# Fused attention and feed-forward layer: value groups over seven passes, two key tiles of the last head pair made in its own pass, second exponential bound for its last bank

## The edit

The 48 value groups of pairs 1 to 3 stand in one list, and passes 0 to 6 take 7, 7, 8, 7, 7, 8 and 4 of them; what a bank reads of the values is waited for by bank. Key tiles 6 and 7 of pass 7 are made in pass 7 itself. The bound of pass 7 is first formed without them and serves banks 0 to 2; the norms of half of its keys are formed again with tiles 6 and 7, and a second bound, in the other `cbias`, serves bank 3. A period in which a group was just ended takes no further piece, and `LIGHT` names the periods of each pass that take a single piece. The loads of the last weights of the output projection, and of the second half of the residual tiles, are issued from the filler queue in pass 7.

```diff
@@ -254,6 +254,7 @@
         pp_free = [0, 0]
         pp_turn = [0]
         opened = [None]
+        midway = [False]
 
         def next_pp():
             if opened[0] is not None:
@@ -262,7 +263,7 @@
             return pp_turn[0] % 2
 
         k_ready, q_ready, v_ready, c_ready = {}, {}, {}, {}
-        v_done = {0: 2 * NTS}
+        v_done, v_seen = {0: 2 * NTS}, {}
 
         def k_group(p, ts):
             i = next_pp()
@@ -363,6 +364,7 @@
                 if c == NCH - 1:
                     opened[0] = new
                 if c % 4 == 3:
+                    midway[0] = (c < NCH - 1)
                     yield PIECE
 
         def k_begin(p, ts):
@@ -410,22 +412,24 @@
         act_c = [0]
         e8_free = [0]
 
-        def squares(p, part):
+        def squares(p, part, halves=(0, 1)):
             src = (kbuf[p % 2][:, 0:2048], kbuf[p % 2][:, 2048:4096], qbuf[p % 2][:, :])[part]
             wait(dve, s_dve, max(k_ready[p], q_ready.get(p, 0)))
             wait(dve, s_pe, sq_free[0])
-            for h in range(2):
+            for h in halves:
                 s_dve.inc(dve.tensor_mul(sq[:, h * 1024:(h + 1) * 1024],
                                          src[:, h * 1024:(h + 1) * 1024],
                                          src[:, h * 1024:(h + 1) * 1024]))
             sq_at[0] = s_dve.n
 
-        def norms(p, part):
+        def norms(p, part, slices=(0, 1, 2, 3)):
+
             i = next_pp()
             wait(pe, s_dve, max(pp_free[i], sq_at[0], preset))
             for j in range(4):
                 mm = pe.matmul(pp[i][32 * j:32 * j + 32, :], onesb[:, :],
-                               sq[:, j * 512:(j + 1) * 512], start=True, stop=True)
+                               sq[:, slices[j] * 512:(slices[j] + 1) * 512],
+                               start=True, stop=True)
             s_pe.inc(mm)
             sq_free[0] = s_pe.n
             wait(dve, s_pe, s_pe.n)
@@ -461,8 +465,10 @@
             wait(act, s_act, s_act.n)
             act_c[0] = s_act.inc(act.activation(kq[:, 0:2], kq[:, 2:4], AF.Exp, scale=0.5))
             wait(dve, s_act, s_act.n)
-            c_ready[p] = s_dve.inc(dve.scalar_tensor_tensor(
-                cbias[p % 2][:, 0:1], kq[:, 0:1], -1.0, kq[:, 1:2],
+
+            again = p in c_ready
+            c_ready["all" if again else p] = s_dve.inc(dve.scalar_tensor_tensor(
+                cbias[(p + again) % 2][:, 0:1], kq[:, 0:1], -1.0, kq[:, 1:2],
                 op0=ALU.mult, op1=ALU.mult))
 
         pending = []
@@ -492,28 +498,30 @@
                 pending.append((tick[0] + 1 + every * k, lambda t=t, n=s_pe.n: x1_load(t, n)))
             pending.sort(key=lambda e: e[0])
 
+
+        VALUES = [7, 7, 8, 7, 7, 8, 4]
+        v_list = [(v, ts, h) for v in range(1, NPASS // 2) for ts in range(NTS) for h in range(2)]
+
         def filler(p):
 
 
 
             n = p + 1
-            v = (p + 2) // 2
-            groups = []
-            if 2 * v < NPASS:
-                lo = 0 if p % 2 == 0 else NTS // 2
-                groups = [(v, ts, h) for ts in range(lo, lo + NTS // 2) for h in range(2)]
+            last = n == NPASS - 1
 
             def some_values(count):
                 for _ in range(count):
-                    if groups:
-                        yield from v_begin(*groups.pop(0))
-
-            yield from k_begin(n, 0)
-            if p % 2 == 0 and 0 < p and v < NPASS // 2:
-
-                wait(pool, s_pe, s_pe.n)
-                load_wv(v)
-            for ts in (1, 2, 3):
+                    if v_list and v_left[0] > 0:
+                        v_left[0] -= 1
+                        v, ts, h = v_list.pop(0)
+                        yield from v_begin(v, ts, h)
+                        if (ts, h) == (0, 0) and v == 2:
+
+                            wait(pool, s_pe, s_pe.n)
+                            load_wv(3)
+
+            v_left = [VALUES[p]]
+            for ts in (0, 1, 2, 3):
                 yield from k_begin(n, ts)
             yield from q_begin(n, 0)
             squares(n, 0)
@@ -521,28 +529,27 @@
             norms(n, 0)
             yield LAST
             yield from k_begin(n, 4)
-            if n == NPASS - 1:
+            if last:
                 x_done(range(0, 4), 5)
-            for ts in (5, 6, 7):
-                yield from k_begin(n, ts)
+            yield from k_begin(n, 5)
+            if not last:
+                yield from k_begin(n, 6)
+                yield from k_begin(n, 7)
             yield from q_begin(n, 2)
-            squares(n, 1)
+            if last:
+                squares(n, 1, (0,))
+            else:
+                squares(n, 1)
             yield from q_begin(n, 3)
-            norms(n, 1)
+            norms(n, 1, (0, 1, 0, 1) if last else (0, 1, 2, 3))
             yield LAST
-            if groups:
-                yield from some_values(1)
-            else:
-                yield from turn_on(None)
+            yield from some_values(1)
             squares(n, 2)
-            if n == NPASS - 1:
-
-                x_done(range(4, 8), 8)
             if n + 2 < NPASS:
                 wait(pool, s_pe, s_pe.n)
                 load_wk(n + 2)
                 load_wq(n + 2)
-            yield from some_values(2)
+            yield from some_values(2 if not last else 1)
             norms(n, 2)
             spread(n)
             yield LAST
@@ -551,7 +558,26 @@
             yield LAST
             yield from some_values(1)
             roots(n)
-            yield from some_values(3)
+            yield from some_values(8)
+            if last:
+
+                yield from k_begin(n, 6)
+                wait(pool, s_pe, s_pe.n)
+                for piece in (6, 7, 1):
+                    wo_load(piece)
+                yield from k_begin(n, 7)
+                yield from turn_on(None)
+                wait(pool, s_pe, s_pe.n)
+                wo_load(0)
+                squares(n, 1, (1,))
+                x_done(range(4, 8), 5)
+                yield LAST
+                norms(n, 1, (2, 3, 2, 3))
+                spread(n)
+                yield LAST
+                gather_max(n)
+                yield LAST
+                roots(n)
 
         def fillers():
             for p in range(NPASS - 1):
@@ -582,10 +608,11 @@
 
         def fill(pieces_now):
 
+
             for _ in range(pieces_now):
                 if next(work, None) != PIECE:
                     return False
-            return True
+            return midway[0]
 
         norms(0, 2)
         squares(0, 1)
@@ -595,6 +622,8 @@
         spread(0)
         for _ in v_group(0, NTS - 1, 1):
             pass
+        wait(pool, s_pe, s_pe.n)
+        load_wv(2)
         gather_max(0)
         roots(0)
 
@@ -606,7 +635,8 @@
                 for n, (segs, mask) in enumerate(bs):
                     plan.append(dict(p=p, g=g, unit=p * NBANK + g, segs=segs, mask=mask,
                                      first=(n == 0), last=(n == len(bs) - 1),
-                                     opens=(g == 0 and n == 0)))
+                                     opens=(g == 0 and n == 0),
+                                     late=(p == NPASS - 1 and g == NBANK - 1)))
         exp_at = {}
         pt_at = {}
         pv_at = {}
@@ -620,7 +650,7 @@
             kt, qt = kbuf[p % 2], qbuf[p % 2]
             if j >= 2:
                 wait(pe, s_act, exp_at[j - 2])
-            if s["opens"]:
+            if s["opens"] or s["late"] and s["first"]:
                 wait(pe, s_dve, max(k_ready[p], q_ready[p]))
             for kb, q0, w, so in s["segs"]:
                 for h in range(2):
@@ -633,8 +663,10 @@
             wait(act, s_pe, s_pe.n)
             if s["opens"]:
                 wait(act, s_dve, c_ready[p])
+            if s["late"] and s["first"]:
+                wait(act, s_dve, c_ready["all"])
             exp_at[j] = s_act.inc(act.activation(pt[j % NPT][:, :], buf[:, :], AF.Exp,
-                                                 bias=cbias[p % 2][:, 0:1]))
+                                                 bias=cbias[(p + s["late"]) % 2][:, 0:1]))
             pt_at[j] = (s_act, s_act.n)
 
         def masks(j):
@@ -666,10 +698,13 @@
                 wait(pe, pt_at[j][0], pt_at[j][1])
                 if s["first"]:
                     wait(pe, s_dve, evac_at[0])
-                if s["opens"]:
-                    while v_done[p // 2] < 2 * NTS:
+                if s["opens"] or s["mask"]:
+
+                    while v_done.get(p // 2, 0) < 4 * (s["g"] + 1):
                         next(work)
-                    wait(pe, s_dve, v_ready[p // 2])
+                    if v_seen.get(p // 2, 0) < v_ready[p // 2]:
+                        v_seen[p // 2] = v_ready[p // 2]
+                        wait(pe, s_dve, v_ready[p // 2])
             for kb, q0, w, so in s["segs"]:
                 for half in range(2):
                     h = half ^ turn_of_heads
@@ -831,6 +866,8 @@
                 return
```

(14 more changed lines are left out.)

## The computation

```python
def reference(x, Wq, Wk, Wv, Wo, w_gate, w_up, w_down):
    # attn: Q, K, V = heads of x @ W.T; causal softmax(Q K^T / 8) V; then @ Wo.T
    x = layernorm(x + attn(x, Wq, Wk, Wv, Wo))
    wg, wu, wd = w_gate / 127, w_up / 127, w_down / 127
    x = layernorm(x + (silu(x @ wg.T) * (x @ wu.T)) @ wd.T)
    return x
```

## Baseline

| | us |
|---|---|
| timed runs of the kernel before | 1306.36, 1448.77 (median), 1481.3 |
| the profiled execution, its own time | 1305.8 |
| its span on the slowest core | 1304.8 |
| spans of the eight cores | 1295.9 to 1304.8 |
| TensorE matmuls busy | 1248.8 (96%) |
| ScalarE busy | 706.6 (54%) |
| VectorE busy | 446.8 (34%) |
| GpSimd busy | 182.8 (14%) |
| chain that ended last | TensorE 87%, ScalarE 5%, DMA 3%, issue 2%, VectorE 2% |

### Profiler output for the unedited kernel

How to read it: one execution, slowest core, us unless ns; L and a number is a source line. 1 busy time by engine, 2 the same in 40 slices (tenths; PEclk the granted TensorE clock), 3 DMA queues, 4 the chain that set the end, 5 groups by cost and what they waited for, 6 DMA issues and landing times.

```text
span 1304.8 us, 26451 instructions; the slowest of 8 cores (1295.9 to 1304.8 us)
## 1 busy us (share of the span) xinstructions
PE 1248.8 (96%) x9968; PEld 676.3 (52%) x9968; DVE 446.8 (34%) x807; ACT 706.6 (54%) x792; POOL 182.8 (14%) x258
## 2 busy tenths in 40 slices
PE   4989999999999999999988999999999999999997
PEld 2645756656657566565444544444444444444443
DVE  1444243343443334424242575212221222132123
ACT  0058878888788898888998755111112211301123
POOL 2002112122021111211323010210011011101100
PEclk9999999999999999999998999999999999999999
DMA  9922323323233232223673023850245134504512
GB/s 151 165 38 50 58 51 59 59 58 59 42 66 58 50 66 43 50 47 61 138 178 99 10 74 121 284 158 19 81 148 157 67 108 150 163 31 132 159 49 112
DMA packets 39447, 119.83 MB, mean 92 GB/s; under 512 B 13344, under 2 KB 13344, under 8 KB 37152
## 3 DMA queue, kind: packets, MB, share of 16 engines
q0 software_dynamic: 24672, 100.68, 32.7%
q1 hardware_dynamic: 14656, 17.47, 4.2%
HBM read 145.13 MB, written 27.39 MB: 132 GB/s over the span
## 4 chain that ended last, share of the span: by engine, by line
PE 87%; ACT 5%; DMA 3%; issue 2%; DVE 2%; POOL 0%; DVEq 0%; ACTq 0%; POOLq 0%
PE pp L354 20%; PE ops L678 16%; PE dps L1130 13%; PE gps L1076 13%; PE ups L1070 13%; PE sps L628 9%; ACT pt L636 5%; DMA xb<-xP 3%; PE dps L975 3%; PE pp L312 1%; PE tps L1001 0%; PE pp L273 0%; DVE pt L656 0%; PE pp L291 0%; DVE sq L418 0%
## 5 line engine op out<-in xcount | busy, mean ns | idle before, releaser
L636 ACT ACTIVATE pt<-sps,cbias 128x1024 bf16<-128x1024 f32 x544 | 571.5, 1118 | 92.8 <-PE sps L628 87.0
L678 PE MATMUL ops<-pt,vbuf 64*65 64x512 bf16 (+3 forms) x2560 | 331.0, 346 | 7.3 <-DVE pt L656 4.1
L1082 ACT ACTIVATE sgb<-gps 128x512 bf16<-128x512 f32 x96 | 57.3, 597 | 369.5 <-PE gps L1076 369.5
L628 PE MATMUL sps<-qbuf,kbuf 64*128 64x512 bf16 (+3 forms) x1280 | 220.6, 347 | 12.3 <-ACT pt L636 11.2
L678 PEld LDWEIGHTS ops<-pt,vbuf 64*65 64x65 bf16 x2560 | 153.3, 108 | 91.0 <-issue 26.3
L354 PE MATMUL pp<-xb,wkq 64*128 64x512 bf16 x1344 | 187.5, 379 | 4.1 <-DVE kbuf L370 2.5
L1070 PE MATMUL ups<-x1T,wgu 128*128 128x512 bf16 x768 | 181.4, 379 | 0.0
L1076 PE MATMUL gps<-x1T,wgu 128*128 128x512 bf16 x768 | 181.4, 379 | 0.0
L1130 PE MATMUL dps<-wd,hbuf 128*128 128x512 bf16 x768 | 166.4, 379 | 0.0
L1085 DVE SCALAR_TENSOR_TENSOR hbuf<-ups,sgb 128x512 bf16<-128x512 f32 x96 | 66.4, 692 | 260.7 <-ACT sgb L1082 260.7
L720 POOL TENSOR_TENSOR ofm<-ostg,lb 64x512 bf16<-64x512 f32 x64 | 82.2, 1284 | 365.0 <-DMA lb<-linvd 362.6
(11 more groups left out here) (71 smaller groups left out, 604.9 us busy)
## 6 DMA issues: line engine op xcount, KB each, us to landing
wgu<-wgub POOLq DMA_DIRECT2D x96, 512.0 KB, 3.8
wgub<-wguP POOLq DMA_DIRECT2D x24, 512.0 KB, 5.8
xb<-xP POOLq DMA_DIRECT2D x8, 1024.0 KB, 36.8
lb<-linvd SPq DMA_DIRECT2D x32, 256.0 KB, 3.6
x<-xtok POOLq DMA_DIRECT2D x16, 512.0 KB, 5.8
yout<-x SPq DMA_DIRECT2D x15, 512.0 KB, 2.6
wdb<-wdP POOLq DMA_DIRECT2D x12, 512.0 KB, 5.8
wd<-wdb POOLq DMA_DIRECT2D x6, 1024.0 KB, 6.6
```

Source lines behind the costliest of these rows:

```text
L628: mm = pe.matmul(buf[:, h * 512 + so:h * 512 + so + w], kt[r, kb * 128:kb * 128 + 128], qt[r, g * 512 + q0:g * 512 + q0 + w], start=True, ...
L636: exp_at[j] = s_act.inc(act.activation(pt[j % NPT][:, :], buf[:, :], AF.Exp, bias=cbias[p % 2][:, 0:1]))
L678: mm = pe.matmul(ops[:, h * 512 + q0:h * 512 + q0 + w], vt[r, c0:c0 + 65], pt[j % NPT][r, h * 512 + so:h * 512 + so + w], start=(s["first" ...
L1082: gps_free[0] = s_act.inc(act.activation(sgb[j][:, :], gps[:, :], AF.Silu, scale=QS))
```

## On the chip

The edit hardly moved the run time (-0.29%).

The changed kernel took 1302.44 us (median of nine runs, 1300.69 to 1305.12) against 1305.88 us for the kernel before in the same comparison: a ratio of 0.9971, 95% interval 0.9962 to 0.998. That is 3.4 to 3.8 us less. The ratio leaves out executions that the chip disturbed, such as those at 1448.77 and 1481.3 us.

The account below looks back on a forecast made before the run. The prediction took TensorE to bound passes 0 to 5 and ScalarE to lead passes 6 and 7. It summed 6.8 - 1.4 - 0.7 = 4.7 us less than 1306.36 us, forecasting 1302 us, range 1294 to 1308.

Parts of the forecast that it names:

- Four groups leave passes 0 to 5, 6.8 us less: Passes 0, 1, 3 and 4 each lose one value group of 1.71 us on TensorE, nearly all on the path: 6.8 us less.
- Pass 6 goes from 12 to 14 groups, and ScalarE's slack hides 2 of 3.4 us, so it pays 1.4: Pass 6 gets 3.4 us more TensorE work; slack beside ScalarE hides about 2 us, so the pass lengthens by 1.4 us.
- a risk of pass 7, a queue that falls behind: In pass 7, key groups and the second bound hold up the filler queue; part of the slower case of about 1309 us.
- 74 us for such a pass: Passes 6 and 7, led by ScalarE at 37 exponentials in 40 us, take 68 x 1.08 = 74 us each.
- The two key groups fill the hole at the start of pass 7, for 0.7 us: At the start of pass 7 the groups fill idle TensorE time; second norms, maximum and roots cost about 0.7 us.
- the clock of 0.91: At the start of pass 7, TensorE's granted clock was 0.91, with TensorE busy only 30.6 of 40 us.
- The strongest rival, output tiles pushed behind attention, 1309 us: Pass 7's queue is held up, four half output tiles (1.71 us each) fall behind attention: about 1309 us; no separate chance given.
- Its other half, turns lost by the queue's rule: In the same rival, ending a period's filling at each finished group wastes turns; included in about 1309 us, no separate chance.

## Review

### Why the prediction was right in its number and wrong in its account

The forecast was 1302 us and the time 1302.44 us; a gain of 4.7 us was forecast and 3.4 to 3.8 were measured. The terms behind it did not come out so well.

Some words first. Filler work is what TensorE does between attention steps: projections of keys, queries and values in groups, taken from one queue. A pass has 24 periods, and a period takes one or two pieces, a piece being half a group. "Paced evenly" means that the periods with a single piece are chosen so that the queue keeps up with its deadlines. Pass times are medians over the eight cores of one execution; ratios are to the kernel before on the same chip.

**The main cause of the outcome.** Up to the end of pass 5 the kernel won 4.4 us from four value groups taken out of the TensorE-bound passes; pass 6 gave 3.9 of it back. These two nearly cancel. The gain that reached the end is mostly 2.1 us at the start of pass 7 (median over the cores 82.3 to 80.2 us), where TensorE waited less for a late DMA, and 1.1 us after attention. With the value groups put back alone, the key tiles left in pass 7 and pass 6 paced evenly, the kernel ran at 0.9929 of the time before; with both parts and even pacing at 0.9944; the change itself, with uneven pacing, at 0.9971. Beside the moved key tiles the spread value groups bring no gain that was measured. The lever is the two key tiles made in pass 7 and the loads shifted with them: with even pacing and no spread groups, the kernel ran at 0.9997 with these tiles in pass 6 and at 0.9929 with them in pass 7, which shortened pass 6 from 74.8 to 73.0 us and pass 7 from 87.2 to 80.3. Without the moved tiles spreading does show a gain, 0.9997 to 0.9973, but not from TensorE's work: 4.7 us were won up to the end of pass 5 and 4.7 paid in pass 6. What is seen of the gain is a pass 7 that waited less (87.2 to 85.3 us); the rest is not explained.

**Four groups leave passes 0 to 5, 6.8 us less.** The direction was right, the price too high. Passes 1 to 4, of which three lose a group, fell from 338.4 to 334.9 us, 1.15 us a group and 4.6 us for four, where 1.71 us had been taken from the feed-forward stage's matmul rate. Eight full-size matmuls do take 1.71 us in the feed-forward stage. A likely reading, argued and not tried, is that two periods with one piece stand where a period with two stood, and a period with half a group is short enough on TensorE for ScalarE to pace it, so that part of the saving is waited away.

**Pass 6 goes from 12 to 14 groups, and ScalarE's slack hides 2 of 3.4 us, so it pays 1.4.** This step failed. Pass 6 took 82.5 us and not 78.6. Paced evenly it took 73.0, 74.8, 77.9 and 79.5 us with 10, 12, 14 and 16 groups: about 1.1 us for each group, the same as in the TensorE-bound passes, and 3.1 us for the step from 12 to 14 where 1.4 had been forecast, so little of the 2 us of slack was there. So work moved from passes 0 to 4 into pass 6 is paid there in full (77.9 less 73.0 for four groups, against the 4.6 us saved). On top came what the forecast named only as a risk of pass 7, a queue that falls behind: in the last period of pass 6 five half groups and the maximum were pulled out nearly at once, ScalarE idled 8.5 us, and with only the single-piece periods set otherwise pass 6 lasted 77.9 us, 4.6 less. The order of calls in the diff would have shown it: 18 of 24 periods allowed one item and six allowed two, 30 at most, and 14 groups are 28 pieces with four short items beside them.

**The kernel before paced pass 6 badly too.** The same 12 groups, spread in single pieces, took 74.8 us and not 78.6. The forecast had 74 us for such a pass from 37 ScalarE instructions in 40 us, as if pass 6 ran at that pace all through. On the slowest core it ran at it only in its second half: 34 instructions in the 39 us from 587 us on, then 37 in the next 39.

**The two key groups fill the hole at the start of pass 7, for 0.7 us.** They cost nothing: on cores where TensorE waited under 1 us for GpSimd, pass 7 took 79.9 us before and on most of them 79.8 us after, second bound included. The forecast read the hole and the clock of 0.91 as free room for work. It missed what made pass 7 up to 4.8 us longer on the slow cores: the small copy of the softmax sums and the store of their reciprocals slow among large loads (8.1 and 6.7 us on one core's chain before, 9.2 us for the store after), GpSimd's scaling late, and TensorE waiting up to 4.3 us for a free buffer. In the kernel before its granted clock then fell on the five cores that waited 1.7 us or more (to 0.50 between 690 and 695 us on the slowest core, which had waited 1.8 us). With only the last eight residual loads (512 KB each) issued 23 steps later and a little closer together, pass 7 took 79.7 to 79.8 us on every core, and the ratio went from 0.9971 to 0.9948. How much of the change's own 2.1 us in pass 7 comes from the key groups and how much from its shifted loads was not separated.

**The strongest rival, output tiles pushed behind attention, 1309 us.** It did not happen: ten output tiles of 16 matmuls stand behind attention in both kernels. Its other half, turns lost by the queue's rule, was near the truth one pass earlier.

**Why the number still fit.** A gain over-priced by 2.2 us, a give-back under-priced by 2.5 us, and some 3 us from pass 7 and the end, where a loss of 0.7 had been booked: the errors cancelled. That the number came so close is luck.

The 1.1 us after attention are not explained. A core takes about 551.6 or about 553.3 us there; in the profiled executions four cores had the longer one before and one after.

### What to carry to other kernels

Work taken out of a stretch bound by one engine is a gain only if the stretch that receives it has slack that was measured by adding work; here a pass that looked ScalarE-bound paid for each added group as much as the bound passes saved. Count the turns of a work queue against its deadlines: items forced at their deadline can starve the other engine for the whole burst, here 8.5 us of ScalarE and 4.6 us of the pass. And where eight cores run one program and the slowest counts, look at what differs between cores first: here eight loads begun later were worth about 3 us, nearly as much as the whole change.

### What the hardware showed beyond the expected

- A 4 KB store on SyncE's queue took 9.3 us to come through behind three loads of GpSimd's queue (two of 512 KB, one of 256 KB), 3.3 us behind the one of 256 KB alone, and at most 2.2 us behind none. A kernel that made pass 6 3.8 us shorter by pacing, with eight loads bunched into 4.3 us at its end, waited longer behind it, 4.9 to 9.5 us on every core, and took 0.9997 of the time before.
- TensorE's granted clock fell at the start of pass 7 mostly where TensorE had waited: in the kernel before it stayed at 1.00 on the three cores that waited under 1 us and fell on the five that waited 1.7 us or more. The wait alone doesn't decide it: with the forced items gone, one core fell to 0.83 for ten microseconds without a long wait and another kept 1.00 behind one of 3.3 us. With 9.2 us of waiting it was 0.51 over ten microseconds, that is mostly at the lower of its two levels; with four extra matmuls in each of five thin periods, in an execution without long waits, it stayed at 1.00 on all cores. The Trainium skill, page "TensorE: Matmul & The Clock Gate", section "What's actually happening", says that the low clock is the default and that activity lifts it. These rows agree. The extra matmuls were worth nothing that the comparison could show (0.9965 beside 0.9971); on cores that waited under 1 us for GpSimd they made pass 7 about 1.1 us longer.
